# Attention maxima of the first two units from fp32 strip matmuls, without row moves

## The chip, the cores and the metric

The kernel runs on all 8 NeuronCores of one Trainium2 chip. The batch of 16 sequences is split, two per core, and the cores do not talk to each other. The metric is the device time of the slowest core, in microseconds.

## What is computed

Per sequence: a layer norm, cross attention with 16 heads of dimension 8 over the channels, a residual, a second layer norm, and a feed-forward layer with quantised weights and activations.

```python
# x: (128 channels, 256), context the same
q = Wq @ layernorm(x) + bq;  k = Wk @ context + bk;  v = Wv @ context + bv
dot = einsum('bhdt,bhds->bhts', q, k) / sqrt(8)          # 16 heads, T = S = 256
dot = mask * dot - (1 - mask) * 1e6
x = x + einsum('bhts,bhds->bhdt', softmax(dot) * mask, v)
h = rmsnorm(layernorm(x)) * w_norm                        # 256 wide
value, gate = split(act_quant(h) @ weight_quant(w_gv).T)  # 2 x 1024
out = x + ffn_residual + act_quant(value * silu(gate)) @ weight_quant(w_out).T
```

`weight_quant` divides by the mean magnitude of the whole weight matrix, rounds and clips to -1, 0, 1. `act_quant` scales each row by its largest magnitude and rounds to 8 bits.

## The kernel before

It is written by hand on the five engines, each with a fixed order and with semaphores between them. B = 2 sequences, b is the sequence.

**Units.** The 16 heads of a sequence are worked in `SLOTS` = 4 units of `STRIPS` = 4 heads, so 8 units u in all, u = 4b + q; a unit has two pairs of heads.

**Projection.** TensorE projects keys and queries in fp32 (`project`, L985) and values (`project_values`, L996, with the bias by a one-row matmul, L997). VectorE adds bias and mask (`evacuate`, L674) and cuts each fp32 value into three bf16 parts (L679, L683; ScalarE copies two of them in `copy_parts`, L504, L506).

**Stacks.** For the scores to have fp32 accuracy from bf16 matmuls, the parts are stacked on partitions: `qstk` and `kstk` hold, per head, 6 products of 8 rows and 6 mask rows, and two rows for the maximum. A row move is a DMA of 64 KB that takes the 8 channels of all 16 heads of one part into 8 rows of the stack (`load_rows` on SyncE's queue, L291; the same on GpSimd's, L377, L381, L393, L399); the mask rows come from `m_row` (L308, L383, L401). Before that the whole stacks of 128 rows are filled, keys with ones, queries with zeros (L646, L386, L490).

**Maxima.** `scores(u, pair)` (L1033) makes four matmuls of 128x256, with 30 rows (`FIRST_ROWS`) while only the first rows are there and 128 rows (`STACK_ROWS`) later. VectorE takes the row maxima (`maxima`, L716), splits them into two bf16 parts (L723, L724), TensorE transposes them (L1068), VectorE copies them out (L728), and a DMA on SyncE's queue writes them into the query stack (`load_maxima`, L298, `qstk<-mT`).

**Softmax.** `scores_transposed` (ST below, L1055) makes the scores again, transposed and minus the maximum; ScalarE takes exponentials (L545), two heads in flight; `values` (L1083) multiplies by the values, denominators along. ST follows the scores by `LAG` = 3 units. `keep_warm` (L1002) matmuls of ones stand between the first scores and write nothing that is used.

**Weights.** Six cuts of 512 KB (L278, L281) are loaded from SyncE's queue; ScalarE sums magnitudes (`magnitudes`, L522); at `TOTALS_STEP` TensorE adds them over partitions and VectorE makes the scale (`winv`, L743); GpSimd rounds (L409, L412), VectorE clips (L749).

**End.** `copy_first` on ScalarE (L551), `split_first` on GpSimd (L420), then `gather` and `normalise` on VectorE (L757 to L845), and the feed-forward layer.

## Time and profile before

| | us |
|---|---|
| median of 3 runs | 99.22 (98.07 to 99.55) |
| profiled execution: span of the slowest core (core 6) | 95.2 |
| spans of the 8 cores | 92.2 to 95.2 |
| busy PE / DVE / ACT / POOL in that span | 72.6 / 64.5 / 45.7 / 42.1 |

The span runs from the first to the last instruction. The profiled execution is one of its own; what lies around its span is taken as the difference to the median of the runs, 99.2 - 95.2 = 4.0 us, and both kernels carry it. PE is TensorE, DVE VectorE, ACT ScalarE, POOL GpSimd, SP SyncE, whose part here is to issue DMAs.

### The profile page before, as it was taken

To read this page: it belongs to the slowest core of one execution; us is meant where nothing else is said; L and a number is where in the kernel's file an instruction comes from. 1 tells how busy PE (TensorE), PEld (TensorE's weight loads), DVE (VectorE), ACT (ScalarE), POOL (GpSimd) and SP (SyncE) were. 2 spreads that over 40 slices of the span, in tenths; PEclk is the share of its full clock that TensorE was granted. 3 is DMA by queue.
4 is the path that set the end of the run, shared out by engine and by line. 5 is a ranking of instruction groups with operands and counts; after the bars stand their busy time and mean duration, and the time that the engine had idled before them with its cause. 6 is when DMAs were issued, how large, how long until landed. Compare 5 with 4: busy or idle time off the path is not lost.

```text
span 95.2 us, 1810 instructions; the slowest of 8 cores (92.2 to 95.2 us)
## 1 busy us (share of the span) xinstructions
PE 72.6 (76%) x477; PEld 41.3 (43%) x478; DVE 64.5 (68%) x159; ACT 45.7 (48%) x81; POOL 42.1 (44%) x64
## 2 busy tenths in 40 slices
PE   0049993079999997299999999999941992999850
PEld 0027670044456574153356443444831461377630
DVE  3649837126652659146549998997999899993930
ACT  0973697900041321387266668995101851790320
POOL 6739989900360000000029963686585693082000
PEclk9999999999999999955599999999999669579999
DMA  0889977999689964100000000000000000000011
GB/s 16 272 201 182 311 85 86 156 293 115 65 137 190 177 139 132 41 0 0 2 0 2 7 2 2 2 7 0 3 0 0 0 0 0 7 0 0 0 55 59
DMA packets 4933, 6.53 MB, mean 69 GB/s; under 512 B 936, under 2 KB 3816, under 8 KB 4924
## 3 DMA queue, kind: packets, MB, share of 16 engines
q1 hardware_dynamic: 4132, 5.38, 26.2%
q0 software_dynamic: 624, 0.83, 6.9%
q10 hardware_dynamic: 168, 0.22, 0.7%
q8 instruction: 4, 0.07, 0.3%
q14 instruction: 5, 0.04, 0.2%
HBM read 4.35 MB, written 0.26 MB: 48 GB/s over the span
## 4 chain that ended last, share of the span: by engine, by line
PE 38%; DMA 20%; DVE 15%; issue 15%; POOL 3%; ACT 3%; SPq 2%; DVEq 1%; POOLq 0%; ACTq 0%
PE ps L1033 11%; PE ps L1002 10%; DMA qstk<-m_row 8%; DMA qstk<-mT 7%; PE ps L1055 6%; DMA columns<-in_columns 5%; PE ps L1083 5%; PE ps L1109 3%; DVE den_swapped L769 2%; DVE num L780 2%; ACT probs L545 1%; PE ps L1144 1%; DVE stats L786 1%; DVE hr L911 1%; POOL root L435 1%
## 5 line engine op out<-in xcount | busy, mean ns | idle before, releaser
L716 DVE TENSOR_REDUCE mneg<-ps 128x4 f32<-128x1024 f32 x16 | 19.5, 1219 | 15.1 <-PE ps L1033 15.1
L1002 PE MATMUL ps<-ones 128*128 128x256 bf16 x134 | 22.8, 333 | 0.0
L545 ACT ACTIVATE probs<-ps 128x512 f32<-128x512 f32 x32 | 17.3, 596 | 6.3 <-PE ps L1055 6.2
L1002 PEld LDWEIGHTS ps<-ones 128*128 128x128 bf16 x134 | 15.0, 117 | 7.2 <-issue 3.5
L1033 PE MATMUL ps<-kstk,qstk 128*128 128x256 bf16 (+1 forms) x64 | 13.3, 350 | 4.6 <-DMA qstk<-m_row 4.6
L409 POOL TENSOR_SCALAR w_raw<-w_raw,winv 128x1024 f32<-128x1024 f32 x6 | 6.8, 1138 | 21.6 <-DVE winv L743 21.6
L522 ACT ACTIVATE w_ternary<-w_raw 128x1024 bf16<-128x1024 f32 x6 | 6.3, 1050 | 14.6 <-DMA w_raw<-in_gv 10.5
L1055 PE MATMUL ps<-qstk,kstk 128*128 128x256 bf16 x64 | 11.0, 296 | 2.6 <-DMA qstk<-mT 2.4
L1033 PEld LDWEIGHTS ps<-kstk,qstk 128*128 128x128 bf16 (+1 forms) x64 | 6.7, 119 | 10.0 <-issue 8.1
L1083 PE MATMUL ps<-probs,vpad 128*32 128x256 f32 x128 | 11.0, 405 | 0.0
L1055 PEld LDWEIGHTS ps<-qstk,kstk 128*128 128x128 bf16 x64 | 5.4, 101 | 7.7 <-issue 6.9
L1109 PE MATMUL ps<-w_ternary,hT 128*128 128x512 bf16 x15 | 5.3, 515 | 1.5 <-ACT hT L568 1.5
L985 PE MATMUL ps<-ctxr,wT 128*128 128x256 f32 x4 | 2.3, 666 | 4.8 <-DMA ctxr<-in_context 4.8
L1083 PEld LDWEIGHTS ps<-probs,vpad 128*32 128x32 f32 x128 | 3.1, 110 | 4.0 <-issue 3.6
L412 POOL TENSOR_SCALAR w_ternary<-w_raw 128x1024 bf16<-128x1024 f32 x4 | 4.2, 1046 | 0.6 <-POOL w_raw L409 0.6
L454 POOL TENSOR_TENSOR wu<-gated,value_copy 128x512 f32<-128x512 f32 x2 | 2.5, 1270 | 3.3 <-DVE uinv L882 3.1
L568 ACT ACTIVATE hT<-ps 128x256 bf16<-128x256 bf16 x2 | 0.8, 383 | 6.6 <-PE ps L1104 6.6
L490 ACT ACTIVATE qstk<-ones 128x2048 f32<-128x2048 f32 x2 | 3.8, 1900 | 0.0
L393 POOL DMA_DIRECT2D kstk<-parts_k x6 | 3.6, 603 | 0.0
L769 DVE RECIPROCAL den_swapped<-den 128x256 f32<-128x256 f32 x2 | 3.5, 1752 | 0.1
L575 ACT ACTIVATE th<-ps,gate_scale 128x512 f32<-128x512 f32 x4 | 2.7, 688 | 1.7 <-PE ps L1109 1.7
L401 POOL DMA_DIRECT2D kstk<-m_row x1 | 0.6, 607 | 6.3 <-DVE m_row L697 6.3
(127 smaller groups left out, 117.2 us busy)
## 6 DMA issues: line engine op xcount, KB each, us to landing
w_raw<-in_gv SPq DMA_DIRECT2D x4, 512.0 KB, 10.4
w_raw<-in_wo SPq DMA_DIRECT2D x2, 512.0 KB, 11.7
qstk<-parts_q SPq DMA_DIRECT2D x11, 64.0 KB
kstk<-parts_k POOLq DMA_DIRECT2D x10, 64.0 KB, 9.2
X<-in_x SPq DMA_DIRECT2D x2, 128.0 KB, 3.9
ctxr<-in_context SPq DMA_DIRECT2D x2, 128.0 KB, 4.0
columns<-in_columns SPq DMA_DIRECT2D x1, 256.0 KB, 5.1
y<-hr SPq DMA_DIRECT2D x2, 128.0 KB, 1.8
```

The costliest lines, as they stand in the source:

```text
L409: rounded = nc.gpsimd.tensor_scalar(w, w, winv[:, n:n + 1], ROUND, ALU.mult, ALU.add)
L412: nc.gpsimd.tensor_scalar(w_ternary[:, c], w, 1.0, -ROUND, ALU.mult, ALU.add).then_inc(cut_rounded, 1)
L490: nc.scalar.activation(stack, ones[:, 0:1].to_broadcast(stack.shape), ACT.Copy, scale=0.0).then_inc(qstk_set, 1)
L522: nc.scalar.activation(w_ternary[:, c], w_raw[:, c], ACT.Abs, accum_out=wsum[:, c:c + 1]).then_inc(cut_summed, 1)
L545: nc.scalar.activation(probs[:, u % 3, j:j + heads], ps[:, st_bank(h):st_bank(h) + heads], ACT.Exp).then_inc(exp_ready, heads)
L716: nc.vector.tensor_reduce(mneg[:, u, n * pair:n * (pair + 1)], src.rearrange("p h (k s) -> p (h k) s", k=TB), AX.X, ALU.max, negate=True). ...
L769: done["inverse", b] = mark(nc.vector.reciprocal(den_swapped[:, b], den_own[:, b]))
L1002: nc.tensor.matmul(bank(where, T), ones[:].bitcast(BF16)[:, 0:P], ones[:].bitcast(BF16), start=True, stop=True)
L1033: last = nc.tensor.matmul(bank(S_BANK + 2 * pair + n, T, k * T), qstk[0:height, b, g, k * P:(k + 1) * P], kstk[0:height, b, g, :], start=T ...
L1055: last = nc.tensor.matmul(bank(st_bank(h), T, k * T), kstk[0:STACK_ROWS, b, g, k * P:(k + 1) * P], qstk[0:STACK_ROWS, b, g, :], start=True ...
L1083: last = nc.tensor.matmul(region(b, q // 2)[32 * j:32 * j + 32], vblocks[:, b, k, q, 32 * j:32 * j + 32], probs[:, u % 3, j, k * T:(k + 1) ...
L1109: last = nc.tensor.matmul(bank(where), hT[:, b, k, :], wgvT[:, k, at:at + HALF], start=(k == 0), stop=(k == KCH - 1))
```

## The change

Units 0 and 1 (eight heads of sequence 0) get their row maxima from other matmuls. The projection weights of these heads are copied into `w_strip`, in which each head has a strip of 32 columns, of which 8 are used; `project_strip` projects into a layout with a head on partitions 32j to 32j+7 and a mask row at 32j+8. `strip_scores` then makes fp32 matmuls on 9 rows at partition 32j, straight from the evacuated projections. The stacks are still needed for ST of all units and for the scores from unit 2 on.

The 463 KB tile of broadcast columns is gone: a vector of 896 values is loaded and spread over partitions by one-row matmuls (`spread`, three of 256 columns), and ScalarE copies them out. Stacks are not filled; the matmuls read 54 rows (scores) or 56 (ST), and two rows of ones come by DMA. The `keep_warm` matmuls between projections and scores are gone; 8 stand at the start.

Weight cuts 1 to 5 are loaded from ScalarE's queue: cuts 1 and 2 after the values of both sequences are evacuated, cut 3 behind the magnitudes of cut 1, cuts 4 and 5 in the loop of exponentials, in which the magnitudes of cuts 2 to 5 also stand, one behind each unit. `TOTALS_STEP` is 6. The cutting of sequence 1's keys and queries goes to GpSimd, their evacuation stands between the first maxima on VectorE, and the transposes of the first maxima come later on TensorE.

```diff
-TOTALS_STEP = 5
-EARLY = 2
-ALL_ROWS = (2, 1)
-WARM_PROJECT, WARM_KEYS, WARM_SCORES, WARM_LAST_SCORES, WARM_HIDDEN, WARM_DOWN = 6, 4, 6, 8, (30, 14), (30, 6)
+STRIP_UNITS = 2
+STRIP_ROWS = HD + 1
+ALL_ROWS = (3, 1)
+STACK_ROWS = MAX_ROW + 2
 LAST_UNITS = 5
 LAG = 3
+SMALL = 2 + 4 + 2 + 4 + 2
+TOTALS_STEP = 6
+WARM_START, WARM_HIDDEN, WARM_DOWN = 8, (30, 14), (30, 6)
 S_BANK, ST_BANK, MISC = 0, 4, 7
 O_BANKS = ((6, 6), (0, 1))
 H_BANK, GATE_BANK, VALUE_BANK, OUT_BANK = (7, 1), (2, 0), (4, 2), (6, 5)
-PROJECT_BANK = {"k": 4, "q": 5, "v": 6}
...
+            sp.dma_start(*cut_move(0)).then_inc(ld_cut[0], 16)
+            load_rows("k", 0, (0, 2, 1), first_rows[0])
+            sp.wait_ge(m_row_set, 1)
+            sp.dma_start(*mask_move("k", 0)).then_inc(first_rows[0], 16)
+            sp.dma_start(*mask_move("q", 0)).then_inc(first_rows[0], 16)
+            load_rows("q", 0, (0, 1, 2), first_rows[0])
+            sp.dma_start(*mask_move("k", 1)).then_inc(first_rows[1], 16)
+            sp.dma_start(*mask_move("q", 1)).then_inc(first_rows[1], 16)
+            load_rows("k", 1, (0, 2, 1), first_rows[1])
+            load_maxima(0)
+            load_rows("q", 1, (0, 1, 2), first_rows[1])
+            load_maxima(1)
+            for u in range(2, UNITS):
                 load_maxima(u)
...
+            def load_other_rows(n, b):
+                for product in (5, 3, 4) if n == "k" else (4, 3, 5):
+                    part = (QUERY_PARTS if n == "q" else KEY_PARTS)[product]
+                    if part == 2:
+                        pool.wait_ge(low_ready[n], b + 1)
+                    else:
+                        pool.wait_ge(copied[n], 2 * b + part + 1)
+                    pool.dma_start(*row_move(n, b, product)).then_inc(pool_rows[b], 16)
+            def cut_keys_and_queries(n):
+                pool.wait_ge(full_ready[n], B)
+                nc.gpsimd.tensor_tensor(rest[n][:, 1], full[n][:, 1], upper(full[n][:, 1]),
+                                        ALU.subtract).then_inc(rest_ready[n], 1)
+                pool.wait_ge(rest_ready[n], B)
+                nc.gpsimd.tensor_tensor(parts[n][:, 1, 2], rest[n][:, 1], upper(rest[n][:, 1]),
+                                        ALU.subtract).then_inc(low_ready[n], 1)
...
+            for b in range(B):
+                pool.dma_start(*one_rows_move(b)).then_inc(pool_rows[b], 16)
+            load_other_rows("k", 0)
             input_root(1)
-            pool.wait_ge(qstk_set, 1)
-            pool.wait_ge(copied["q"], 1)
-            pool.dma_start(*row_move("q", 0, 1)).then_inc(pool_first_rows[0], 16)
-            pool.wait_ge(m_row_set, 1)
-            pool.dma_start(*mask_move("k", 0)).then_inc(pool_first_rows[0], 16)
             scale_mask(1)
-            cut_mask(1)
-            nc.gpsimd.memset(kstk[:, 1].rearrange("p g t -> p (g t)").bitcast(F32), ONE_ONE).then_inc(kstk_set[1], 1)
...
-            load_key_rows(1)
+            load_other_rows("q", 0)
+            cut_keys_and_queries("k")
+            load_other_rows("k", 1)
+            cut_keys_and_queries("q")
+            load_other_rows("q", 1)
...
+            fill_strip_weights()
+            evacuate_mask()
+            full_mask()
+            evacuate_late_vectors()
             copy_parts("k", 0)
             copy_parts("q", 0)
-            act.wait_ge(ld_columns, 16)
             evacuate_v(0)
-            full_mask(1)
-            clear_queries(1)
+            magnitudes(0)
             copy_parts("k", 1)
             copy_parts("q", 1)
-            for c in range(CUTS):
-                magnitudes(c)
-                if c == 3:
-                    evacuate_v(1)
+            evacuate_v(1)
+            load_cut(1)
+            load_cut(2)
+            magnitudes(1)
+            load_cut(3)
...
+                if u < CUTS - 2:
+                    magnitudes(u + 2)
+                if u < CUTS - 4:
+                    load_cut(u + 4)
...
+            def evacuate_strip(n, u):
+                i = "qk".index(n)
+                if n == "q":
+                    dve.wait_ge(qmask_set, 1)
+                else:
+                    dve.wait_ge(key_mask_set, 1)
+                dve.wait_ge(strip_projected[n], u + 1)
+                nc.vector.scalar_tensor_tensor(out=strip[n][:, u], in0=bank(STRIP_BANK[n][u], T),
+                                               scalar=strip_bias[:, 2 * i + u:2 * i + u + 1],
+                                               in1=qmask[:, 0] if n == "q" else key_mask[:], op0=ALU.add,
+                                               op1=ALU.mult).then_inc(strip_ready[n], 1)
...
+            evacuate_strip("k", 0)
             normalise_input(0)
-            dve.wait_ge(ld_columns, 16)
-            evacuate("k", 0, lambda step: moments(1, step))
-            evacuate("q", 0, lambda step: choose_mask_parts(0, step))
-            normalise_input(1)
-            dve.wait_ge(ld_other, 16)
-            evacuate("k", 1)
-            evacuate("q", 1)
+            evacuate("k", 0)
+            cut_rest("k")
+            evacuate_strip("q", 0)
+            cut_low("k")
+            evacuate("q", 0)
+            cut_rest("q")
+            cut_low("q")
+            for step in range(3):
+                moments(1, step)
+            choose_mask_parts(0)
+            choose_mask_parts(1)
+            evacuate_strip("k", 1)
...
+            for u in range(UNITS):
+                maxima(u, 0)
                 if u == 0:
-                    choose_mask_parts(1, 0)
+                    evacuate_strip("q", 1)
+                elif u == 1:
+                    evacuate("k", 1)
                 if u:
                     split_maxima(u - 1)
...
+            def project_strip(n, u):
+                i = "qk".index(n)
+                nc.tensor.matmul(bank(STRIP_BANK[n][u], T), w_strip[:, i, u].rearrange("p j e -> p (j e)"),
+                                 (xl if n == "q" else ctxr)[:, 0], start=True, stop=True).then_inc(strip_projected[n], 1)
...
+            keep_warm(WARM_START)
+            pe.wait_ge(ld_vectors, 16)
+            spread(MASK_BANK, mask_vector, mask_spread)
+            spread(LATE_BANK, late_vector, late_spread)
+            pe.wait_ge(strip_filled, 2)
+            pe.wait_ge(ld_ctx[0], 16)
+            project_strip("k", 0)
+            pe.wait_ge(ld_wqk, 16)
+            project("k", 0)
+            project_strip("k", 1)
+            pe.wait_ge(xl_ready, 1)
+            pe.wait_ge(late_copied, 1)
+            project_strip("q", 0)
+            project("q", 0)
...
+            def strip_scores(u, pair):
+                pe.wait_ge(strip_ready["k"], u + 1)
+                pe.wait_ge(strip_ready["q"], u + 1)
+                if u:
+                    pe.wait_ge(max_ready, 2 * (u - 1) + pair + 1)
+                elif pair:
+                    pe.wait_ge(mask_copied, 1)
+                    pe.wait_ge(key_mask_set, 1)
+                else:
+                    pe.wait_ge(full_ready["k"], 1)
+                for k in range(TB):
+                    for j in (2 * pair, 2 * pair + 1):
+                        rows_of = slice(32 * j, 32 * j + STRIP_ROWS)
+                        last = nc.tensor.matmul(bank(S_BANK + j, T, k * T), strip["q"][rows_of, u, k * P:(k + 1) * P],
+                                                strip["k"][rows_of, u, :], start=True, stop=True)
+                last.then_inc(scored, 1)
...
-                height = STACK_ROWS if q >= ALL_ROWS[b] else FIRST_ROWS
+                height = MAX_ROW if q >= ALL_ROWS[b] else FIRST_ROWS
...
+            strip_scores(0, 0)
+            project_values(0)
+            strip_scores(0, 1)
+            project_strip("q", 1)
+            strip_scores(1, 0)
+            pe.wait_ge(ld_ctx[1], 16)
+            pe.wait_ge(full_ready["q"], 1)
+            project("k", 1)
+            strip_scores(1, 1)
+            pe.wait_ge(xl_ready, B)
+            pe.wait_ge(strip_ready["q"], STRIP_UNITS)
+            project("q", 1)
+            project_values(1)
+            scores(2, 0)
+            transpose_maxima(0)
+            scores(2, 1)
+            scores(3, 0)
+            transpose_maxima(1)
+            for n in range(LAG, UNITS + LAG + 1):
+                u = n - LAG
+                if n == TOTALS_STEP:
+                    weight_total(0)
                 if n == UNITS:
                     transpose_maxima(n - 1)
-                for pair in range(2):
-                    if n < LAG or n in (LAG, LAG + 1) and pair == 0:
...
-                        transpose_maxima(n - 1)
+                if n == UNITS + 1:
+                    weight_total(1)
+                if n < UNITS:
+                    scores(n, 1)
+                if u < UNITS:
+                    scores_transposed(u, 0)
+                    scores_transposed(u, 1)
+                if u:
+                    values(u - 1, 0)
+                if n < UNITS:
+                    transpose_maxima(n - 1)
+                if n < UNITS - 1:
+                    scores(n + 1, 0)
+                if u < UNITS:
+                    scores_transposed(u, 2)
+                    scores_transposed(u, 3)
+                if u:
+                    values(u - 1, 1)
+            pe.wait_ge(winv_ready, 2)
```

On TensorE before, from the fourth score group to ST of unit 0 (L1033 scores, L1002 `keep_warm`, L996 and L997 values, L1068 transposes, L1055 ST):

```order
L1033 MATMUL ps<-kstk,qstk 128x256 x4
L996 MATMUL ps<-wT,ctxr 128x128
L997 MATMUL ps<-columns,ones 128x128
L1002 MATMUL ps<-ones 128x256 x6
L1033 MATMUL ps<-kstk,qstk 128x256 x4
L1068 MATMUL ps<-identb,m 16x128
L1033 MATMUL ps<-kstk,qstk 128x256 x4
L1002 MATMUL ps<-ones 128x256 x8
L1068 MATMUL ps<-identb,m 16x128
L1055 MATMUL ps<-qstk,kstk 128x256 x4
```

And TensorE now, from sequence 0's last projection on (L1112 strip scores, L1053 strip projection, L1058 projections, L1069 and L1070 values):

```order
L1058 MATMUL ps<-xl,wqk 128x256
L1112 MATMUL ps<-strip_k,strip_q 128x256 x4
L1069 MATMUL ps<-wv,ctxr 128x128
L1070 MATMUL ps<-vectors,ones 128x128
...
L1112 MATMUL ps<-strip_k,strip_q 128x256 x4
L1053 MATMUL ps<-xl,w_strip 128x256
L1112 MATMUL ps<-strip_k,strip_q 128x256 x4
L1058 MATMUL ps<-ctxr,wqk 128x256
L1112 MATMUL ps<-strip_k,strip_q 128x256 x4
L1058 MATMUL ps<-xl,wqk 128x256
L1069 MATMUL ps<-wv,ctxr 128x128
L1070 MATMUL ps<-vectors,ones 128x128
```

The scores of units 0 and 1 stand between projections, with no ones between them, and sequence 1's projections have moved behind them.

On ScalarE before, from sequence 1's last part copies to the first exponentials (L522 magnitudes, L516 values, L545 exponentials):

```order
L504 ACTIVATE parts_q<-full_q 128x256
L506 ACTIVATE parts_q<-rest_q 128x256
L522 ACTIVATE w_ternary,wsum<-w_raw 128x1024 x4
L516 ACTIVATE vpad<-ps,columns 128x4x4x8 x2
L522 ACTIVATE w_ternary,wsum<-w_raw 128x1024 x2
L545 ACTIVATE probs<-ps 128x512 x20
```

And the same place now (L558 magnitudes, L553 loads of cuts, L582 exponentials):

```order
L536 ACTIVATE parts_q<-full_q 128x256
L538 ACTIVATE parts_q<-rest_q 128x256
L548 ACTIVATE vpad<-ps,wqk 128x4x4x8 x2
L553 DMA w_raw<-in_gv 128x1024 x2
L558 ACTIVATE w_ternary,wsum<-w_raw 128x1024
L553 DMA w_raw<-in_gv 128x1024
L582 ACTIVATE probs<-ps 128x512 x4
L558 ACTIVATE w_ternary,wsum<-w_raw 128x1024
L553 DMA w_raw<-in_wo 128x1024
L582 ACTIVATE probs<-ps 128x512 x4
```

The load of cut 1 and its magnitudes now stand directly ahead of the first exponential, and four magnitudes and two loads are inside the loop.

## Rows read from the trace of the kernel before

**Rows 1.** The page, parts 1 and 2: busy time; 40 slices of 2.38 us in tenths.
```profile
PE 72.6 (76%) x477; PEld 41.3 (43%) x478; DVE 64.5 (68%) x159; ACT 45.7 (48%) x81; POOL 42.1 (44%) x64
...
PEclk9999999999999999955599999999999669579999
DMA  0889977999689964100000000000000000000011
```

**Rows 2.** The chain that ended last, in order of time: start us, us, what.
```profile
11.57 7.91 DMA qstk<-m_row
...
33.16 6.68 DMA qstk<-mT
...
59.57 0.35 DVE den_swapped L757
```

**Rows 3.** Timeline of the start: start us, us, engine, line, operation, shapes, count, idle before.
```profile
5.96 0.22 DVE L640 SCALAR_TENSOR_TENSOR newton<-root,var_eps 128x1 f32<-128x1 f32 x1 [0.81 <-POOL root L356]
...
6.81 0.41 DVE L665 TENSOR_SCALAR xl<-X,aggr,rstd 128x256 f32<-128x256 f32 x1
...
7.37 1.19 PE L985 MATMUL ps<-xl,wT 128*128 128x256 f32 x2 [1.37 <-DVE xl L665]
...
8.92 0.79 PE L997 MATMUL ps<-columns,ones 1*128 1x128 f32 x2
...
9.64 0.80 PE L996 MATMUL ps<-wT,ctxr 128*128 128x128 f32 x2
```

**Rows 4.** Timeline of the first scores, PE and DVE.
```profile
19.73 1.01 PE L1033 MATMUL ps<-kstk,qstk 30*128 30x256 bf16 x4 [4.62 <-DMA qstk<-m_row]
...
20.67 1.46 PE L1002 MATMUL ps<-ones 128*128 128x256 bf16 x6
20.84 1.23 DVE L716 TENSOR_REDUCE mneg<-ps 128x4 f32<-128x1024 f32 x1 [3.91 <-PE ps L1033]
...
22.06 1.03 PE L1033 MATMUL ps<-kstk,qstk 30*128 30x256 bf16 x4
...
30.43 1.06 PE L1033 MATMUL ps<-kstk,qstk 128*128 128x256 bf16 x4
...
35.04 0.60 PE L1033 MATMUL ps<-kstk,qstk 128*128 128x256 bf16 x4
```

**Rows 5.** Timeline of the hand-over to ST and the exponentials.
```profile
39.97 0.68 PE L1055 MATMUL ps<-qstk,kstk 128*128 128x256 bf16 x4 [2.37 <-DMA qstk<-mT]
40.54 1.06 ACT L522 ACTIVATE w_ternary<-w_raw 128x1024 bf16<-128x1024 f32 x1 [1.63 <-DMA w_raw<-in_wo]
...
41.60 1.06 ACT L545 ACTIVATE probs<-ps 128x512 f32<-128x512 f32 x2
```

**Rows 6.** Timeline of the loop of units and its end, PE, DVE, ACT and POOL.
```profile
45.70 1.08 PE L1083 MATMUL ps<-probs,vpad 128*32 128x256 f32 x8
...
51.05 0.64 PE L1083 MATMUL ps<-probs,vpad 128*32 128x256 f32 x8
...
51.62 0.61 PE L1033 MATMUL ps<-kstk,qstk 128*128 128x256 bf16 x4
...
58.21 0.39 ACT L551 ACTIVATE first_region<-ps 128x256 f32<-128x256 f32 x1
...
64.64 2.20 PE L1083 MATMUL ps<-probs,vpad 128*32 128x256 f32 x24
...
66.77 3.45 PE L1002 MATMUL ps<-ones 128*128 128x256 bf16 x30
...
68.00 0.47 DVE L757 SCALAR_TENSOR_TENSOR den_swapped<-ps,columns,den 128x256 f32<-128x256 f32 x1
```

**Rows 7.** Groups by line: busy us, mean ns of one, idle before.
```profile
L522 ACT ACTIVATE w_ternary<-w_raw 128x1024 bf16<-128x1024 f32 x6 | 6.3, 1050 | 14.6 <-DMA w_raw<-in_gv 10.5 <-DMA w_raw<-in_wo 4.2
L409 POOL TENSOR_SCALAR w_raw<-w_raw,winv 128x1024 f32<-128x1024 f32 x6 | 6.8, 1138 | 21.6 <-DVE winv L743 21.6
```

**Rows 8.** Stretches of the span: PE, PEld, DVE, ACT, POOL busy, granted clock, DMA share, GB/s.
```profile
20.00:25.00 5.00, 5.00 (x23) 2.48 (x22) 3.21 (x4) 0.00 (x0) 0.00 (x0) 1.00 1.05 161
...
40.00:45.00 5.00, 4.80 (x23) 2.22 (x24) 2.75 (x7) 3.68 (x7) 0.00 (x0) 0.54 0.00 0
...
50.00:55.00 5.00, 5.00 (x56) 2.77 (x52) 4.78 (x8) 3.42 (x8) 4.69 (x5) 1.00 0.02 4
```

**Rows 9.** DMA issues: KB each, median us from issue to landing.
```profile
w_raw<-in_gv SPq DMA_DIRECT2D x4, 512.0 KB, 10.4
...
ctxr<-in_context SPq DMA_DIRECT2D x2, 128.0 KB, 4.0
y<-hr SPq DMA_DIRECT2D x2, 128.0 KB, 1.8
```

More of the change, by code:

```diff
@@ L114, in build @@
         qmask = sb("qmask", [P, B, T])
+        key_mask = sb("key_mask", [P, T])
+        w_strip = sb("w_strip", [P, 2, STRIP_UNITS, STRIPS, P // STRIPS])
+        strip = {n: sb(f"strip_{n}", [P, STRIP_UNITS, T]) for n in "qk"}
         full = {n: sb(f"full_{n}", [P, B, T]) for n in "qk"}
@@ L494, in full_mask, with fill_strip_weights @@
-            def full_mask(b):
+            act.wait_ge(ones_set, 1)
+            nc.scalar.activation(table_touch[:], ones[:, 0:1], ACT.Copy).then_inc(table_touched, 1)
+            def fill_strip_weights():
+                act.wait_ge(strip_cleared, 1)
+                act.wait_ge(ld_wqk, 16)
+                for n in range(2):
+                    nc.scalar.activation(w_strip[:, n].rearrange("p q j e -> p (q j) e")[:, :, 0:HD],
+                                         wT[:, n].rearrange("p (d g) -> p g d", d=HD)[:, 0:STRIP_UNITS * STRIPS],
+                                         ACT.Copy).then_inc(strip_filled, 1)
@@ L1003, in keep_warm @@
                                      stop=True)
[L1005 to L1020 removed]
+            pe.wait_ge(ones_set, 1)
@@ L1088, in values, with weight_total @@
                     last.then_inc(pv_done, 1)
-            def weight_totals():
-                pe.wait_ge(sums_ready, 2)
-                pe.wait_ge(ones_set, 1)
-                pe.wait_ge(max_evacuated, TOTALS_STEP - 1)
-                for n in range(2):
-                    last = nc.tensor.matmul(bank(MISC, 1, n), ones[:], wtotal[:, n:n + 1], start=True, stop=True)
-                last.then_inc(totals_ready, 1)
+            def weight_total(n):
+                pe.wait_ge(sums_ready, n + 1)
+                pe.wait_ge(max_evacuated, UNITS if n else TOTALS_STEP - 1)
+                nc.tensor.matmul(bank(MISC, 1, n), ones[:], wtotal[:, n:n + 1], start=True,
+                                 stop=True).then_inc(totals_ready, 1)
             def transpose_h(b):
```

362 lines of the change are left out of this document (157 added, 205 removed).

## The prediction

> **What bounds the kernel now.** I read the busy shares and the slices first: TensorE is busy 76% of the span, but its clock falls in the slices at 40 to 50 us and in the tail, and DMA is near full up to 35 us and nothing later [rows 1]. So there are stages. The chain of waits has two long transfers in its first half: the mask rows of the query stack, 7.91 us from 11.57, and the first maximum, 6.68 us from 33.16 [rows 2]. They end at 19.5 and 39.8, and the first scores (19.73) and the first ST (39.97) start right behind [rows 4, 5]. Between them the first scores go at a pace of 2.35 us a pair, of which 1.4 are `keep_warm` [rows 4]. The first exponential is at 41.60 and waits for ScalarE's own magnitudes of cut 5, which end then [rows 5]. From there units go until `copy_first(0)` on ScalarE at 58.21, which releases GpSimd and then VectorE's chain at 59.57 [rows 2, 6]; the second sequence's gather starts at 68.00, and 27.2 us later the kernel ends. The last stage is VectorE's own chain, which the change leaves alone. So the change is worth what the first exponential moves, plus what the loop of units gains or loses. I call the first exponential E; before, E = 41.6.
>
> **The new start, up to the strips.** All numbers at the slow pace, which is what the first 33 us show. An fp32 128x256 matmul takes 1.19 us alone [rows 3], 0.2 to 0.3 of it drain; in a stream I take 0.85, what four bf16 ones take (1.06 less the drain [rows 4]). A value half takes 0.72 (8.92 to 9.64) [rows 3]. TensorE: 8 `keep_warm` to 3.2, vectors land about as early as X (3.9), three spreads to 6.5, strip k, k, strip k to 9.1. VectorE takes strip k at 7.6, and only then normalises: from `newton` to the end of xl is 1.26 us [rows 3], so xl is ready at 9.3 against 7.2 before. Strip q and q are done at 11.3. VectorE then has eight evacuations and cuts of 0.45 to 0.5, the moments (1.0), two mask choices on 512 instead of 256 elements (0.7 each) and strip k: free for the first maximum at 15.8, against 20.84 [rows 4]. The stack fills that are dropped (1.8 to 1.9 us each) lay beside the loads and are worth nothing here.
>
> **The strip scores.** A pair is four fp32 matmuls, two and two on different partitions. The trace has no matmuls on separate row groups. The nearest row is `values`: eight passes on four column groups in 0.57 to 0.64 us fast and 1.08 slow [rows 6], i.e. four matmuls in the time of one. Taken like that, a pair is 2 x 0.85 = 1.7 us; one after the other it is 3.4. I take 1.7, since the column groups do overlap. TensorEngine Tiling, Key Properties, in the Trainium skill says that going from one tiling to another drains the engine, which speaks against this change, as strips, projections and values now alternate. The trace shows its price: ten matmuls of two kinds take 2.35 us in turn [rows 4] and 10 x 0.213 in a stream, so 0.11 a switch; ten switches would add 1.1 us, and I leave it in the range.
>
> From 15.8 on VectorE and TensorE take turns. TensorE: pair (0,0) to 12.8, values 0 (4 x 0.72) to 15.7, pair (0,1) to 17.4, strip q 1 to 18.3. VectorE: maximum (1.23 [rows 4]) to 17.0, strip q at 18.6 to 19.1, maximum to 20.3, second input normalised to 21.5. TensorE: pair (1,0) 19.1 to 20.8, keys 1, pair (1,1) to 23.4, queries 1 to 24.2, values 1 to 27.1. VectorE: maxima of unit 1 to 22.8 and 24.9, queries 1 evacuated at 25.4. The scores of unit 2 at 27.1 need first rows issued by 18.3; they wait for nothing. The transpose of maximum 0 stands behind them, so it is issued at 28.7 instead of 33.16. Its ring is no longer full of weights: 1.8 us is what the smallest wait shows (the output) [rows 9], so it lands near 31, and ST of unit 0 stands behind one more score pair, near 32.5. That is 7.5 us earlier than 39.97.
>
> **The new wait.** ScalarE now has, ahead of the first exponential, the copies of q 1 (whose rest GpSimd now cuts, done near 27.3), values 1 to 28.5, the issues of two cuts, and the magnitudes of cut 1, which wait for its landing. Queued behind are all exponentials; TensorE can run two heads ahead, and then waits. Cut 1 is issued at 29.0. Landing: no less than 4.0 (128 KB of context), no more than 10.4 (the median of cuts, behind full rings) [rows 9]. In between I work it out: 1.8 us of latency [rows 9], and 512 KB plus six row moves (384 KB) at some 180 GB/s, what the busy stretches move (152 to 161 GB/s at a share near 1 [rows 8], faster for large packets), 5.1 us. So it lands at 35.9. Magnitudes are 1.05 and 0.19 [rows 7], the issue of cut 3 is 0.41: E = 37.6. The gain is 4.0, not 7.5. Sequence 1's query rows are issued behind maximum 0 on SyncE's queue, from 29.2 to 31, and land by 36; scores (4,0) need them, and are still ahead of E. On GpSimd the waits for keys and queries 1 hold only their own row moves.
>
> **The loop.** ScalarE now has four magnitudes (1.25) and two issues (0.45) between exponentials: up to `copy_first(0)`, 20 exponentials of 0.54, that is 10.8, plus 5.0 and 0.9 make 16.7 us; before it took 58.21 - 41.60 = 16.6, with ScalarE waiting for TensorE. Each unit is 3.9, 3.9, 3.4, 3.4, against 3.1 to 3.2 for TensorE at full pace (four groups of 0.44 and two of 0.57, [rows 6]) and 5.3 at half. So the magnitudes fit into what was ScalarE's idle time, if TensorE's pace is as before. `TOTALS_STEP` puts the scale one unit later on VectorE; GpSimd then rounds three cuts at 2 x 1.1 us [rows 7] before `split_first(0)`: from 52.3 (in times of before) to 59.2, where it started that split at 58.8: 0.4 us on the path.
>
> **Sum.** 95.2 - 4.0 + 0.4 = 91.6 span, plus 4.0 around it: **95.6 us**, 3.6% below the median of 99.2. A measurement of this kernel tells about 2% from no change. Its own range, by the switches (+1.1) and a landing one or two us off, is 93.8 to 97.2.
>
> **Rivals.**
>
> Slow clock in the loop. This is the one on the other side. In 20 to 25 us the records grant 1.00, yet 128x256 matmuls take 0.23, the pace of 1.2 GHz, with TensorE busy without a gap [rows 4, 8]; in that stretch 30-row scores alternate with 128-row `keep_warm`. The scores from 30.43 are on 128 rows, and by 35.04 four take 0.60 instead of 1.06: 2.4 GHz [rows 4]. In all 8 cores the change of pace comes a few us after the scores go over to 128 rows. Before ST the engine idles 2.4 us and the clock is at 0.54 in 40 to 45; with 128-row ST, scores and values it is back by 50 [rows 5, 8]. TensorE: Matmul & The Clock Gate, Part 1, in the Trainium skill says that sustained matmul activity releases the half clock; by that rule alone the loop would be fast again as before and 95.6 stands, but 20 to 29 us were sustained and stayed slow. Now scores and ST in the loop have 54 and 56 rows, and only `values` has 128. If that is too little, the loop stays at 1.2 GHz: a half unit is 0.85 + 0.85 + 0.95 = 2.65 instead of 1.55; from E on, 15 ST groups, 7 score groups, 16 value groups and transposes are 34.3 us, so values end at 71.9 instead of at 66.8 [rows 6]. The second gather would start at 72.1 instead of 68.0, and the 30 `keep_warm` behind (3.45 at full pace [rows 6]) cost up to 2.4 more: 103.3 to 105.7, say **104.5**. It decides from the point where the last values end later than 66.8, that is, when more than some four units run slow. For it: the rows named. Against it: `values` is on all rows, and how much it counts no row tells. Partly slow, back at full pace when the scores are through, gives about 100.
>
> Strips one after the other. 3.4 us a pair; the first is hidden by VectorE, three are not: 5.1 us, E = 42.3 as cut 1 moves with it, **100.2**. Against it: the column groups.
>
> The cut lands late, at its former 10.4 us: E = 41.1, **99.1**. For it: it shares the engines with row moves. Against it: no megabyte stands ahead of it. This and the last are no change.
>
> The cut lands early, 4.0 us: E = 34.6, **92.6**.
>
> **How the numbers follow.** Forecast 0.45; slow loop 0.28; strips in series, late cut or a half-slow loop 0.18; early cut 0.09. Predicted is the likeliest, 95.6. Faster by over 2% (below 97.2): 0.45 + 0.09 = 0.54, and a little from a slightly late cut, 0.55; within 2%: 0.17; slower: 0.28. The range for 8 in 10 takes in the early cut and the slow loop: 92.2 to 104.8.
>
> **What would show it.** First maximum near 16 us and not 21; strip scores of four in under 2 us; the first exponential waiting for the magnitudes, released by a DMA of `w_raw`, near 37.6; the clock in the slices behind it back at full by the second unit; ScalarE, not TensorE, with no gap in the loop; the tail from the second gather again 27 us. Wrong would be: TensorE at 0.23 us a matmul through the loop; ST starting later than 36, by a DMA or a row move; or strips of 3.4 us.

## The result and the profile after

The changed kernel takes **112.45 us** (median of 4 runs, 111.40 to 113.15) where the kernel before takes 99.05 on the same chip (4 runs, 98.07 to 99.55): 1.137 of its time, 95% interval 1.124 to 1.150. The forecast was 95.6, the range ended at 104.8, and the sign was the other one. In the profiled execution the span of the slowest core, core 5, is 111.4 us, 16.2 more than before. The profiled execution is the slowest of the four (113.15) and counts as a slow run, 1.6% above the fastest, so its figures are uncertain by about that. What lies around the span is 113.15 - 111.4 = 1.75 us in it, and not 4.0: the profiled execution of the kernel before must have been quicker than the median of its runs, and the 16.2 us between the two spans stand for 13.4 us between the medians.

The page, parts 1 and 2, as in [rows 1]: busy time, then the slices, here of 2.8 us.
```profile
PE 90.4 (81%) x462; PEld 47.5 (43%) x462; DVE 63.3 (57%) x158; ACT 43.7 (39%) x83; POOL 42.7 (38%) x67
...
PEclk9999999999999999999999999999999999558999
DMA  2970265542679883043200000000000000000011
```
TensorE has 15 instructions fewer and is busy 17.8 us longer: the same matmuls last longer. `PEclk` doesn't show it on this core. It has to be read from durations, or from another core: the stretches of core 1 in the same run record a grant of 0.50 (columns as in [rows 8]), with TensorE busy without a gap.
```profile
48.00:60.00 12.00, 12.00 (x70) 5.64 (x69) 6.05 (x14) 6.42 (x12) 2.73 (x3) 0.50 0.14 46
60.00:80.00 20.00, 20.00 (x126) 7.72 (x128) 12.24 (x31) 11.59 (x22) 10.26 (x13) 0.50 0.01 2
```

The start (timeline of core 5, columns as in [rows 3]): a pair of strip scores, four fp32 matmuls that the trace lists as eight instructions (two for each), and the first maximum.
```profile
13.06 2.08 PE L1112 MATMUL ps<-strip_k,strip_q 9*128 9x256 f32 x8
...
17.54 1.20 DVE L779 TENSOR_REDUCE mneg<-ps 128x4 f32<-128x1024 f32 x1
```
The first maximum starts 3.3 us earlier than the 20.84 of [rows 4]. Then the hand-over to ST and the exponentials, as in [rows 5]:
```profile
30.11 1.06 PE L1128 MATMUL ps<-kstk,qstk 30*128 30x256 bf16 x4
...
30.51 0.36 ACTq L553 DMA_DIRECT2D w_raw<-in_gv  x1
...
31.76 0.67 SPq L315 DMA_DIRECT2D qstk<-mT  x1
...
37.55 1.06 ACT L558 ACTIVATE w_ternary<-w_raw 128x1024 bf16<-128x1024 f32 x1 [6.46 <-DMA w_raw<-in_gv]
...
40.21 1.01 PE L1150 MATMUL ps<-qstk,kstk 56*128 56x256 bf16 x4 [4.96 <-DMA qstk<-mT]
40.89 1.08 ACT L582 ACTIVATE probs<-ps 128x512 f32<-128x512 f32 x2 [2.19 <-PE ps L1150]
...
43.81 1.00 PE L1128 MATMUL ps<-kstk,qstk 30*128 30x256 bf16 x4 [2.39 <-DMA qstk<-parts_q]
...
45.45 1.09 ACT L582 ACTIVATE probs<-ps 128x512 f32<-128x512 f32 x2 [3.48 <-PE ps L1150]
```
Maximum 0 is issued 1.4 us earlier than in [rows 2] and yet lands at 40.2, no earlier than before: from issue to landing it takes 8.4 us. The first exponential is 0.7 us earlier, and the second pair, held until 43.81 by sequence 1's query rows, is late. In all 8 cores the first ST starts at 39.4 to 40.5. The chain that ended last shows the query rows as its one long transfer after the start:
```profile
34.01 9.57 DMA qstk<-parts_q
```
The loop and its end, as in [rows 6]:
```profile
48.73 1.03 PE L1128 MATMUL ps<-kstk,qstk 54*128 54x256 bf16 x4
...
49.56 1.06 PE L1150 MATMUL ps<-qstk,kstk 56*128 56x256 bf16 x4
...
50.55 1.08 PE L1180 MATMUL ps<-probs,vpad 128*32 128x256 f32 x8
51.56 1.03 PE L1128 MATMUL ps<-kstk,qstk 54*128 54x256 bf16 x4
...
68.64 0.38 ACT L588 ACTIVATE first_region<-ps 128x256 f32<-128x256 f32 x1 [0.38 <-PE ps L1180]
...
79.88 2.85 PE L1180 MATMUL ps<-probs,vpad 128*32 128x256 f32 x24
...
82.84 0.48 DVE L819 SCALAR_TENSOR_TENSOR den_swapped<-ps,wqk,den 128x256 f32<-128x256 f32 x1 [2.29 <-PE ps L1180]
```
A half unit is 51.56 - 48.73 = 2.83 us, where the prediction counts 1.55 from [rows 6]. The last values end at 82.7 instead of 66.8. `copy_first(0)` waits for TensorE's values, not for anything of ScalarE's. The second gather starts 82.84 - 68.00 = **14.8 us** later; from there to the end it is 28.6 us against 27.2, **1.4 more**. Together that is the 16.2.

### The profile page after: what moved, and what is told of

Read it like the earlier page. It is cut to its first block, busy times and chain, and to the rows that moved or that the text cites. A ratio compares the mean times of both kernels' runs of the same rounds, so it can differ in the third digit from the quotient of the medians.

```text
span 111.4 us, 1788 instructions; the slowest of 8 cores (106.7 to 111.4 us)
## 1 busy us (share of the span) xinstructions
PE 90.4 (81%) x462; PEld 47.5 (43%) x462; DVE 63.3 (57%) x158; ACT 43.7 (39%) x83; POOL 42.7 (38%) x67
## 4 chain that ended last, share of the span: by engine, by line
PE 65%; DMA 11%; issue 9%; DVE 8%; SPq 2%; POOL 1%; DVEq 0%; ACTq 0%; ACT 0%; POOLq 0%
PE ps L1180 14%; PE ps L1150 12%; DMA qstk<-parts_q 9%; PE ps L1128 8%; PE ps L1112 7%; PE ps L1075 4%; PE ps L1204 3%; PE ps L1053 3%; PE ps L1058 3%; DMA vectors<-in_vectors 3%; PE ps L1047 3%; PE ps L1070 2%; PE ps L1069 2%; SPq L308 1%; PE ps L1239 1%
## 5 line engine op out<-in xcount | busy, mean ns | idle before, releaser
L779 DVE TENSOR_REDUCE mneg<-ps 128x4 f32<-128x1024 f32 x16 | 19.5, 1217 | 10.8 <-PE ps L1128 9.3
L582 ACT ACTIVATE probs<-ps 128x512 f32<-128x512 f32 x32 | 17.4, 595 | 19.1 <-PE ps L1150 19.1
L1150 PE MATMUL ps<-qstk,kstk 56*128 56x256 bf16 x64 | 16.6, 412 | 5.0 <-DMA qstk<-mT 5.0
L1180 PE MATMUL ps<-probs,vpad 128*32 128x256 f32 x128 | 16.9, 633 | 0.0
L1128 PE MATMUL ps<-kstk,qstk 54*128 54x256 bf16 (+1 forms) x48 | 12.3, 409 | 3.1 <-DMA qstk<-parts_q 2.4
L1075 PE MATMUL ps<-ones 128*128 128x256 bf16 x88 | 13.1, 314 | 1.4 <-POOL ones L347 1.4
L1150 PEld LDWEIGHTS ps<-qstk,kstk 56*128 56x128 bf16 x64 | 7.8, 134 | 13.4 <-issue 10.5
L1075 PEld LDWEIGHTS ps<-ones 128*128 128x128 bf16 x88 | 9.7, 112 | 5.1 <-issue 2.7
L1128 PEld LDWEIGHTS ps<-kstk,qstk 54*128 54x128 bf16 (+1 forms) x48 | 5.2, 127 | 9.3 <-issue 7.5
L1112 PE MATMUL ps<-strip_k,strip_q 9*128 9x256 f32 x32 | 8.3, 667 | 0.8 <-DVE strip_q L739 0.8
L558 ACT ACTIVATE w_ternary<-w_raw 128x1024 bf16<-128x1024 f32 x6 | 6.3, 1057 | 6.5 <-DMA w_raw<-in_gv 6.5
L1112 PEld LDWEIGHTS ps<-strip_k,strip_q 9*128 9x128 f32 x32 | 4.9, 320 | 3.4 <-issue 2.9
L1047 PE MATMUL ps<-vectors,ones 1*128 1x256 f32 x6 | 2.9, 651 | 1.3 <-DMA vectors<-in_vectors 1.3
```

The source lines that it names most:

```text
L558: nc.scalar.activation(w_ternary[:, c], w_raw[:, c], ACT.Abs, accum_out=wsum[:, c:c + 1]).then_inc(cut_summed, 1)
L582: nc.scalar.activation(probs[:, u % 3, j:j + heads], ps[:, st_bank(h):st_bank(h) + heads], ACT.Exp).then_inc(exp_ready, heads)
L779: nc.vector.tensor_reduce(mneg[:, u, n * pair:n * (pair + 1)], src.rearrange("p h (k s) -> p (h k) s", k=TB), AX.X, ALU.max, negate=True). ...
L1047: last = nc.tensor.matmul(bank(dst, T, lo), ones[0:1, :], vector[:, lo:lo + T], start=True, stop=True)
L1075: nc.tensor.matmul(bank(where, T), ones[:].bitcast(BF16)[:, 0:P], ones[:].bitcast(BF16), start=True, stop=True)
L1112: last = nc.tensor.matmul(bank(S_BANK + j, T, k * T), strip["q"][rows_of, u, k * P:(k + 1) * P], strip["k"][rows_of, u, :], start=True, st ...
```

## The experiments

Two theories. **Rows:** what holds or releases TensorE's clock is how many rows its matmuls read; 54 and 56 rows in the loop keep it at 1.2 GHz. **Hand-over:** the loop starts cold after the wait for maximum 0 (4.96 us idle), the late query rows follow, and the slow pace goes on from there whatever the rows.

**One line of the kernel before: its stacks read on 56 rows.**
```diff
-STACK_ROWS = P
+STACK_ROWS = MAX_ROW + 2
```


> The kernel before with one number changed: later scores and all ST read 56 rows of the stacks instead of 128; fills, keep_warm, order and every DMA stay. Theory (rows): the loop of units never leaves the slow clock, a half unit takes 2.9 us as after the change and not 1.55, values end near 78 us instead of 66.8, and the kernel takes 108 to 111 us. Rival (the clock stayed low because keep_warm was taken out between the first scores and because the engine idled 5 us ahead of the first ST): both are as before here, so 98 to 100 us.

Measured: 111.0 us (4 runs, 109.5 to 112.6); the kernel before on that chip 97.64 (7 runs, the slowest 99.58). Its page, a stretch of core 3, the slowest, and TensorE's timeline there:
```profile
PEclk9999999655555555555555555555559998559999
```
```profile
48.00:60.00 12.00, 12.00 (x70) 5.97 (x70) 4.99 (x12) 4.16 (x8) 6.44 (x6) 0.50 0.01 2
```
```profile
35.88 1.03 PE L1033 MATMUL ps<-kstk,qstk 56*128 56x256 bf16 x4
...
50.03 1.03 PE L1033 MATMUL ps<-kstk,qstk 56*128 56x256 bf16 x4
...
51.85 1.08 PE L1083 MATMUL ps<-probs,vpad 128*32 128x256 f32 x8
...
52.95 1.03 PE L1033 MATMUL ps<-kstk,qstk 56*128 56x256 bf16 x4
```
The first ST is at 40.03 as before, nothing else of the change is in it, and the row count alone costs 13.4 us: as much as the whole change. Here the record agrees with the durations in all 8 cores (mean grant 0.67 to 0.74). On all of them every group of scores and ST from the first ST to the end of the loop is at the slow pace. One core of the eight, core 7, had been at the full pace for a while ahead of it, on 56-row scores with `keep_warm` on 128 rows between them:
```profile
32.78 0.61 PE L1033 MATMUL ps<-kstk,qstk 56*128 56x256 bf16 x4
```
It idled 2.11 us before its first ST and did not come back up. So a mix with enough matmuls on all rows can be at the full pace; the loop is not such a mix.

**Keep-warm on fewer rows.** In the kernel before, the matmuls of ones read 56 rows and the stacks stay at 128.
```diff
-ones[:].bitcast(BF16)[:, 0:P], ones[:].bitcast(BF16), start=True,
+ones[0:56].bitcast(BF16)[:, 0:P], ones[0:56].bitcast(BF16), start=True,
```


> The kernel before, in which the keep_warm matmuls read 56 rows instead of 128; same count, columns and order, nothing that is used changes. Theory (rows, whatever the matmul is for): the stretch from 20 us on, where the pace rose at 33 once scores had 128 rows, stays slow to the first ST; in the loop ST and scores have 128 rows and the clock comes back there as before; in the tail the clock is lower. 99 to 103 us. Rival (only scores and ST count, or the share of busy time): the pace rises at 33 as before, and the time is 97 to 99.

Measured: 99.83 us (4 runs), ratio 1.028 (1.022 to 1.034). Timeline of TensorE:
```profile
33.26 1.04 PE L1033 MATMUL ps<-kstk,qstk 128*128 128x256 bf16 x4
...
38.90 1.88 PE L1002 MATMUL ps<-ones 56*128 56x256 bf16 x8
...
40.92 1.03 PE L1055 MATMUL ps<-qstk,kstk 128*128 128x256 bf16 x4
...
50.30 0.60 PE L1033 MATMUL ps<-kstk,qstk 128*128 128x256 bf16 x4
```
Before, a score group took 0.60 at 35.04 [rows 4], and all 8 cores were at the full pace ahead of the first ST. Here none is: on this core the pace stays low until about 49, on the others until 46 to 49. The rows count in `keep_warm` too, whose result nobody uses. Of the 2.6 us between the medians some 1.2 stand in the tail, where `keep_warm` reads 56 rows as well: from the second gather to the end it is 28.4 us instead of 27.2.

**The changed kernel with filled stacks of 128 rows.**
```diff
-height = MAX_ROW if q >= ALL_ROWS[b] else FIRST_ROWS
+height = FULL_ROWS if q >= ALL_ROWS[b] else FIRST_ROWS
...
-kstk[0:STACK_ROWS, b, g, k * P:(k + 1) * P],
-qstk[0:STACK_ROWS, b, g, :], start=True, stop=True)
+kstk[0:FULL_ROWS, b, g, k * P:(k + 1) * P],
+qstk[0:FULL_ROWS, b, g, :], start=True, stop=True)
```
The edit also brings back the fills of the stacks and the waits of the row moves for them.

> The changed kernel with stacks filled and read on 128 rows in later scores and in ST; strips, loads and the missing keep_warm stay. Theory (rows): the clock comes back within two units, a half unit is 1.55 us, and the kernel takes 98 to 102 us. Rival (missing keep_warm and the idle time): the loop stays at 2.9 us a half unit, 111 to 114 us.

Measured: 103.29 us (5 runs), ratio 1.053 (1.039 to 1.067), a little above the 98 to 102 expected. Timeline of TensorE:
```profile
42.84 1.01 PE L1170 MATMUL ps<-qstk,kstk 128*128 128x256 bf16 x4 [7.14 <-DMA qstk<-mT]
...
44.49 1.01 PE L1148 MATMUL ps<-kstk,qstk 30*128 30x256 bf16 x4 [0.43 <-DMA qstk<-parts_q]
...
51.24 1.08 PE L1200 MATMUL ps<-probs,vpad 128*32 128x256 f32 x8
52.26 0.69 PE L1148 MATMUL ps<-kstk,qstk 128*128 128x256 bf16 x4
52.78 0.60 PE L1170 MATMUL ps<-qstk,kstk 128*128 128x256 bf16 x4
```
Rows give back 8.4 points of the 13.7. With ST starting even later than in the changed kernel (40.7 to 42.9 over the cores, against 39.4 to 40.5) the pace still comes back at 51 to 54 in all 8 cores, so a cold start is not what keeps it down. What is left, 5%, is not the rows: ST is late, and the first gather is at 64.42 instead of 59.57. Part of that may be the fills that this run brings back; no run takes them apart.

**Only ST on 128 rows; the scores keep 54.** Against the last experiment:
```diff
-height = FULL_ROWS if q >= ALL_ROWS[b] else FIRST_ROWS
+height = MAX_ROW if q >= ALL_ROWS[b] else FIRST_ROWS
```


> The changed kernel with whole, filled 128-row stacks for ST alone; the scores in the loop keep 54 rows. Which of the two counts? If the rows of every matmul count alike, a mix of 54-row scores (a third of the group time), 128-row ST and 128-row values is between: either it still holds the slow pace (TensorE 0.24 us a 128x256 matmul through the loop, 109 to 113 us) or it goes up a little later than with both on 128 rows (104 to 107 us against 103.3). If only ST counted, it would equal the kernel with both on 128 rows, 103.3.

Measured: 108.15 us (4 runs, 106.9 to 110.2), ratio 1.085 (1.074 to 1.097). It lies between the two ranges expected, because the cores part. Timeline of core 6, and of core 0:
```profile
65.62 1.03 PE L1148 MATMUL ps<-kstk,qstk 54*128 54x256 bf16 x4
66.58 0.88 PE L1170 MATMUL ps<-qstk,kstk 128*128 128x256 bf16 x4
67.39 0.64 PE L1200 MATMUL ps<-probs,vpad 128*32 128x256 f32 x8
```
```profile
51.77 1.04 PE L1200 MATMUL ps<-probs,vpad 128*32 128x256 f32 x8
52.74 0.61 PE L1148 MATMUL ps<-kstk,qstk 54*128 54x256 bf16 x4
```
Core 0 goes up at 52.7, as with all on 128 rows; cores 1, 3, 4, 5 and 7 go up between 55 and 64, with 54-row scores still running; cores 6 and 2 only at 66.6 and later, when these are through. One program does all of this: spans are 99.7 to 105.8. So the rows of the scores count too, beside those of ST.

**Clock up at the entry, 56 rows kept.** 22 `keep_warm` ahead of the first ST and 14 behind it.
```diff
+if u == 0:
+    pe.wait_ge(v_padded, TB * B)
+    keep_warm(early[0], V_BANK)
 if u < UNITS:
     scores_transposed(u, 0)
     scores_transposed(u, 1)
+if u == 0:
+    keep_warm(early[1], V_BANK)
```


> The changed kernel with 22 keep_warm matmuls ahead of the first ST and 14 behind it, where TensorE idled; stacks stay at 54 and 56 rows. If what counts is the clock on entry, the loop runs at 1.55 us a half unit and the kernel takes 99 to 102 us. If 56 rows cannot hold the clock, it falls back in the first units, and the kernel takes 109 to 113 us.

Measured: 111.44 us, ratio 1.141 (1.127 to 1.155). Timeline of TensorE on core 6, the slowest:
```profile
43.93 0.61 PE L1128 MATMUL ps<-kstk,qstk 30*128 30x256 bf16 x4
44.62 1.07 PE L1150 MATMUL ps<-qstk,kstk 56*128 56x256 bf16 x4
45.62 1.08 PE L1180 MATMUL ps<-probs,vpad 128*32 128x256 f32 x8
```
The pace was full from the first ST (40.01) on, and fell at 44.6 with TensorE busy; on every core it is down by 48.3 and stays down through the loop. Work like that of the loop, on 54 and 56 rows with only `values` on 128, neither raises the clock nor holds it. That ends the hand-over theory as an explanation of the loop.

**The hand-over itself.** Cuts 1 and 2 loaded ahead of the evacuation of values 0, in the changed kernel and in the one on 128 rows.
```diff
+load_cut(1)
+load_cut(2)
 evacuate_v(0)
...
-load_cut(1)
-load_cut(2)
```


> The changed kernel with the loads of weight cuts 1 and 2 issued ahead of the values of sequence 0 (near 18 us) instead of behind those of sequence 1 (near 30.5 us). Theory: the row moves of sequence 1 that land at 43.6 were held up by that megabyte; the first maximum lands near 35 instead of 40, scores of unit 4 start near 37 instead of 43.8, and the kernel, still on the slow clock, takes 105 to 108 us. Rival: the moves hold each other up, and it stays at 111 to 113 us.

> The changed kernel with 128-row stacks and with cuts 1 and 2 loaded before the values of sequence 0: the two earlier edits together. If rows and loads are separate costs, the gain of the early loads (some 2 to 3 us) adds to that of the rows: 100 to 101.5 us, scores of unit 4 near 42. If the scale of the weights bounds the loop instead (GpSimd's rounding ahead of the first gather), little is gained: 102.5 to 103.5.

Measured: 109.74 us, ratio 1.125 (1.111 to 1.138), and on 128 rows 100.69, ratio 1.037 (1.032 to 1.042). That is 1.2 and 1.6 points less than without the early loads, but the intervals overlap in both cases, so the gain is likely and not shown. The first time lies between its two expected ranges, the second in its range. Timeline of core 0 of the 128-row one:
```profile
32.87 1.01 PE L1148 MATMUL ps<-kstk,qstk 30*128 30x256 bf16 x4 [3.74 <-DMA qstk<-parts_q]
...
41.50 1.01 PE L1170 MATMUL ps<-qstk,kstk 128*128 128x256 bf16 x4 [3.52 <-DMA qstk<-mT]
```
A megabyte among the row moves of 14 to 30 us delays the first rows, and so the scores of unit 2 and the transpose of maximum 0 behind them, and eats part of what it gives. The wait of 3.74 us is that of core 0, the slowest; on the others it is 0.2 to 3.1.

**Another route for maximum 0.** On 128 rows with the cuts early, ScalarE's queue writes maximum 0, so that the query rows on SyncE's queue don't wait for it.
```diff
-load_maxima(0)
...
+act.wait_ge(max_evacuated, 1)
+act.dma_start(qstk[MAX_ROW:MAX_ROW + 2, 0, 0:STRIPS, :].rearrange("p g (k t) -> p (g k) t", k=TB),
+              mT[:, 0, :]).then_inc(max_loaded[0], 16)
```


> The last one, and the first maximum is written by a DMA from ScalarE's queue, which is empty then, instead of SyncE's, behind the row moves; SyncE's query rows of sequence 1 no longer wait for it. If the order in SyncE's queue held the maximum up, it lands within 3 us of its issue, near 35, and ST of unit 0 starts there instead of at 38 to 40; the rows land 2 to 3 us earlier; 98.5 to 101 us. If the 16 engines are simply full, it lands after 6 us as before and the time stays.

Measured: 100.47 us (4 runs, 99.75 to 101.29) against 97.21, without an interval; the profiled run stands at the upper end of these. Core 0 there has maximum 0 issued at 35.3 and the first ST at 41.91, 6.6 us later. Over the 8 cores this takes 5.4 to 6.6 us, where it was 6.7 to 8.7 with the move on SyncE's queue. So the place in the queue may be worth about 1.4 us, from one execution of each, and it isn't the main part: a landing within 3 us, as the queue theory wanted, is seen on no core.

**Magnitudes in the wait.** On top of that, cut 3 early too, magnitudes 2 and 3 ahead of the first exponential, 4 and 5 behind units 1 and 2, and `TOTALS_STEP = 5` again.
```diff
-TOTALS_STEP = 6
+TOTALS_STEP = 5
...
+magnitudes(2)
+magnitudes(3)
+load_cut(4)
+load_cut(5)
```


> The last one, and cut 3 is loaded with cuts 1 and 2, the magnitudes of cuts 2 and 3 stand ahead of the first exponential, where ScalarE idles, those of 4 and 5 behind units 1 and 2, and the scale is made at step 5 as before the change. In the run with 128 rows the chain went through GpSimd's rounding, 56.6 to 63.6 us, and the first gather was at 64.4. Theory: the scale is some 3 us earlier, the rounding is off the chain, and the kernel takes 95 to 98 us. Rival: the magnitudes delay the first exponentials by as much, 98 to 101 us.

Measured: 100.13 us (5 runs), ratio 1.030 (1.022 to 1.038). The first gather is at 61.70, and GpSimd's rounding is no longer ahead of it; the first ST (41.93) is as late as ever. That is less than one point against the plain early cuts, within the intervals, and it is the rival of the expectation that came true.

**No load beside the row moves.** The changed kernel on 128 rows, and cuts 1 and 2 are issued only once maximum 0 has landed.
```diff
+act.wait_ge(max_loaded[0], 16)
 load_cut(1)
 load_cut(2)
```


> The changed kernel with 128-row stacks, and ScalarE issues cuts 1 and 2 only once the row move of maximum 0 has landed, so that no load of weights stands beside it. Theory that the loads' traffic holds the row move: it lands in 2 to 4 us instead of 7 to 8, the first ST starts near 35 to 37, and the first exponential, which waits for the cut, is later by some 3 us, 105 to 107 us in all. Rival, that the row moves themselves fill the queues and engines: it lands in 6 to 8 us as before, and the time is 107 to 110 us.

Measured: **101.25 us** (4 runs), ratio 1.017 (1.006 to 1.028), 3.6 points below the same kernel without the wait (2.0 us in the medians, and the kernel before was 1.0 slower in this round), though the cut lands 3 us later. Both times expected, 105 us and more, were too high. The timeline of core 6, SyncE's queue, TensorE and ScalarE:
```profile
31.65 0.67 SPq L317 DMA_DIRECT2D qstk<-mT  x1
```
```profile
36.38 1.01 PE L1171 MATMUL ps<-qstk,kstk 128*128 128x256 bf16 x4 [1.24 <-DMA qstk<-mT]
...
38.86 1.01 PE L1149 MATMUL ps<-kstk,qstk 30*128 30x256 bf16 x4 [1.26 <-DMA qstk<-parts_q]
```
```profile
41.66 1.06 ACT L575 ACTIVATE w_ternary<-w_raw 128x1024 bf16<-128x1024 f32 x1 [10.68 <-DMA w_raw<-in_gv]
```
Maximum 0 lands 4.6 us after its issue (31.65 to 36.3) instead of 10.6 (32.21 to 42.84), the first ST is 6.5 us earlier, and sequence 1's query rows are there at 38.86 instead of 44.49. Seven cores have the first ST at 36.0 to 37.2, core 2 at 39.5, where all were at 40.7 to 42.9. The cut, which fewer row moves stand beside now, takes 5.4 us from its issue at 36.31, where the same core took 7.1 on 128 rows without the wait. So the contention is between the weight loads and the row moves, and it runs both ways. Two stretches of this kernel, one of row moves and one with the loads (the last two columns are DMA share and GB/s):
```profile
22.00:26.00 4.00, 4.00 (x17) 2.19 (x14) 2.73 (x9) 0.52 (x2) 0.61 (x1) 0.50 0.47 78
...
38.00:42.00 4.00, 1.01 (x4) 0.42 (x4) 1.37 (x3) 0.34 (x1) 0.00 (x0) 0.50 0.84 238
```
Scaled to a full share, which is an estimate, the first would be 166 GB/s and the second 283: a byte of a row move takes 1.7 times the engine time. The first exponential now waits for the cut again (42.72).

**Warm entry with 128 rows.** `keep_warm` 22 and 14, as above, in the kernel with magnitudes in the wait.

> The kernel with the three early cuts, magnitudes moved ahead of the exponentials and 128-row stacks, with 22 keep_warm ahead of the first ST and 14 behind it, on 128 rows. If matmuls on 128 rows hold the full clock once it is up, the loop starts at 0.6 us a group of four instead of 1.0, the loop of units gains 3 to 4 us, and the time is 96 to 98 us, about that of the kernel before. If the landing of the row moves or the cuts is what paces the first units anyway, under 1.5 us is gained: 98.5 to 100.

Measured: 101.22 us (4 runs), ratio 1.027 (1.016 to 1.038), the same as without, and above both ranges expected. The timeline of core 2, the slowest, and below it that of core 6:
```profile
35.86 1.01 PE L1152 MATMUL ps<-kstk,qstk 30*128 30x256 bf16 x4 [6.49 <-DMA qstk<-parts_q]
...
40.76 4.27 PE L1099 MATMUL ps<-ones 128*128 128x256 bf16 x22
44.87 0.60 PE L1174 MATMUL ps<-qstk,kstk 128*128 128x256 bf16 x4
...
51.23 0.64 PE L1204 MATMUL ps<-probs,vpad 128*32 128x256 f32 x8
```
```profile
42.15 0.60 PE L1174 MATMUL ps<-qstk,kstk 128*128 128x256 bf16 x4
```
With 128 rows the full pace is held from the first ST through the loop on all 8 cores, which is the counterpart to the run on 56 rows. Seven cores gain by it: their first ST is at 40.3 to 42.2, as in the kernel without, but at the full pace, and their spans are 93.7 to 96.9 us where they were 94.5 to 98.3 over all cores without. Core 2 alone has 99.6. Its 22 matmuls start at 40.76 and stand on its path, because the rows for the scores of unit 2 came at 35.86, 3 to 4 us later than on the other cores (32.1 to 33.0). The time is that of the slowest core, and the early cuts make row moves late on one core more than on the rest: core 0 in the run with the other route is another case (33.68 against 30.3 to 31.6). Why one core is hit stays open.

No version beat the kernel before. Not tried: cut 1 early and cuts 2 and 3 held until maximum 0 has landed, which the last three results point to. The unused rows of the 128-row stacks always held ones against zeros, those of `keep_warm` ones against ones; how much the contents of a row matter beside the number of rows is open too.

## Why the prediction was wrong

**The step that failed: the loop "if TensorE's pace is as before".** The forecast rested on the loop returning to 2.4 GHz; it ran at 1.2 throughout. The rival "slow clock in the loop" named the mechanism and had 0.28. The rows for it were in the prediction: 20 to 25 us at the slow pace, busy without a gap, with 30-row scores, and the change of pace after the scores went to 128 rows in all 8 cores [rows 4, 8]. Against it stood only that `values` is on all rows. No row of [rows 1] to [rows 9] showed TensorE at the full pace in a stretch where scores or ST had fewer rows. A rival with two rows for it and a guess against it should have been the likelier one. The kernel before on 56 rows was busy 12.00 of 12 us and stayed at a grant of 0.50. TensorE: Matmul & The Clock Gate, Part 1, in the Trainium skill gives sustained matmul activity as what releases the half clock; by that rule alone this run would have been fast, so here the measurement decides: rows weigh in it.

**That rival's price, 104.5, was too small.** It took a half unit as 2.65; measured 2.83. Its ST was 0.85 and is 0.99 (50.55 - 49.56), values 0.95 and 1.01. It started the loop 4 us early at E = 37.6, which did not happen (below), and counted the remaining work as 34.3 us from E; from 40.89 to 82.73 it is 41.8. Of these 7.5 the wait for the query rows is 2.4 and 16 half units of 0.18 more are 2.9. The rest is about what the sum left out: an eighth score group behind the first exponential, 1.0, as the scores (4,0) that it counted ahead of E came behind it, and the two weight totals (L1190), 0.6 each. After the second gather it gave up to 2.4, and it is 1.4.

**Landing of maximum 0, priced at 1.8 to 2.3 us, measured 8.4.** The sum took the smallest wait of the trace, that of the output, when nothing else moved. In [rows 2] the same transfer took 6.68, and I put that down to a ring full of weights. It was the nearest row, of the same transfer, and with the loads held it is still 4.6. The query rows "by 36" came at 43.8 for the same reason. So the first exponential was released by ST and not by the magnitudes, at 40.9 instead of 37.6: 0.7 gained instead of 4.0. With the rows put right 5% remain, and holding the loads takes 3.6 points of them away, so the contention of loads and row moves is the larger part; the rest wasn't taken apart.

**Cut 1's landing:** predicted 6.9 us after its issue, measured 7.04 (30.51 to 37.55). The size was right, but the same engines were promised twice: the sum gave the cut its bytes and the row moves their latency.

**Start and strips:** the row groups do overlap: four fp32 matmuls in two pairs take 2.08 us, not 3.4; I said 1.7. Each pair is 0.4 longer, four pairs 1.5. The first maximum is at 17.5 instead of 15.8, and that is not the strips' doing: VectorE is at work without a gap from 12.33 until then, and behind from the start, with xl ready at 10.8 instead of 9.3, as the three spreads end at 7.45 instead of 6.5 and the step from `newton` to xl takes 1.67 instead of 1.26. On TensorE the last projection ahead of the strips ends at 13.1 instead of 11.3. This and the four pairs are about the 3.1 by which maximum 0 is issued later (31.76 instead of 28.7). The 0.11 a switch that I left in the range is not needed for them; no run took it apart. The rival of strips in series was also added up wrong: 37.6 + 5.1 is 42.7 and gives 100.7, not 100.2.

**Around the span, 4.0 us:** measured 1.75 in the changed kernel. The 4.0 also held the distance of one quick execution of the kernel before from its median. In a forecast that applies a change to the median this cancels, and it has no part in the miss.

**ScalarE's magnitudes between the exponentials and `TOTALS_STEP`:** hidden by the slow TensorE in the changed kernel. With 128 rows the chain ran through GpSimd's rounding from 56.6 to 63.6, 4.8 us late at the first gather, of which the late ST is 2.9. From `copy_first(0)` to the first gather it was 1.90 us there (62.52 to 64.42), 1.36 before (58.21 to 59.57), and 1.21 with both moved (60.49 to 61.70). So the later rounding costs 0.5 to 0.7 us on one core each, near the 0.4 of the sum; moving both gave 0.6 us in the median, within the noise.
